# Layer 1 of a four-layer graph kernel in steps that mix several batches, with ones in the last feature's row and GpSimd taking two of VectorE's operations

### What is the reference?

```python
def layer_1(feat, adj, W, a_1, a_2, a_12, W_1, W_2):
    h = feat @ W
    logits = (h @ a_1).swapaxes(1, 2) + h @ a_2 + (h @ a_12) @ h.swapaxes(1, 2)
    e = where(adj > 0, leaky_relu(logits, 0.2), -9e15)
    attention = softmax(e, axis=-1)
    return elu(feat @ W_1 + (attention @ feat) @ W_2)

x = layernorm(x + layer_0(x, adj))
x = layernorm(x + layer_1(x, adj))   # the layer of the diff
x = layernorm(x + layer_2(x, adj))
x = layernorm(x + layer_3(x, adj))
```

### Which lines change?

Layer 1's steps are now numbered t, and on each engine a step takes the transposes of batch t, projections, logits and row maxima of t-1, the softmax and attention product of t-2, elu of t-3 and the normalization of t-4. The steps 17 to 19 alternate with the first graphs of layer 2. The last of the 128 feature rows of the transposed x holds ones; w12c and bil have the weights with that feature's row taken out of the others, so the term of a_2 comes with the u projection and the matmuls with wa2 are gone. GpSimd subtracts the row maximum ahead of one exponential over the batch, and adds x ahead of the statistics. The softmax's denominator comes from a column of ones beside y2. ScalarE, not VectorE, copies the transposed x.

```diff
-def later_layers(eng, layer1, layer2, layer3):
-    every_batch(eng, layer1, before=True, after=1)
+def later_layers(layer1, layer2, layer3):
+    for t in range(BATCHES + 1):
+        layer1(t)
     for t in range(-4, 0):
         layer2(t)
-    layer1(BATCHES + 1, 1, BATCHES // 2)
+    for t in range(3):
+        layer1(BATCHES + 1 + t)
+        layer2(t)
     two_layers(layer2, layer3)
...
-        w1_at = add(w1T[:], nat["L1_gnn_W"])
+        w1_at = add(w1T[:], nat["L1_gnn_W"], center[:])
+        for half in range(2):
+            add(w12c[:, cols(half)], center[:], w12[:, cols(half)])
...
-        add(bil[:], w1T[:], a12w[:], a12w_at)
+        add(bil[:, 0:D - 1], w1T[:], a12w[:, 0:D - 1], a12w_at)
+        add(bil[:, D - 1:D], w1T[:], a_cols[:, 1:2], w1_at)
-        add(wa2[:], w1T[:], a_cols[:, 1:2].broadcast_to([128, 128]), w1_at)
...
 GpSimd
-                norm_pool(pool, 1, b, s, turn)
+                b = t - 4
+                    norm_pow(pool, 1, b, b % 2, b // 2)
+                b = t - 1
+                    pool.wait_ge(sem("L1_max"), b + 1)
+                    nc.gpsimd.tensor_tensor(p, p, nm1[b % 2][:].unsqueeze(2).broadcast_to([128, G, N]), ALU.add)\
+                      .then_inc(sem("L1_less_max"), 1)
+                b = t - 3
+                    pool.wait_ge(sem("L1_elu"), b + 1)
+                    nc.gpsimd.tensor_tensor(yb[b % 2][:], elu[b % 2][:], x_of(b), ALU.add)\
+                      .then_inc(sem("L1_y_done"), 1)
+                b = t - 4
+                    norm_scale(1, b, b % 2, range(G))
...
 ScalarE
-                    for g in range(G):
-                        last = nc.scalar.activation(e1[1 - s][:, cols(g)], lk[1 - s][:, cols(g)], ACT.Exp,
-                                                    bias=nm1[1 - s][:, g:g + 1], accum_out=den1[1 - s][:, g:g + 1])
+                    nc.scalar.activation(e1[s][:], lk[s], ACT.Exp).then_inc(sem("L1_exp"), 1)
+                    nc.scalar.copy(xT[t % 2][0:D - 1, :], bank[0][0:D - 1, :]).then_inc(sem("L1_xT"), 1)
...
 VectorE
+            for s in range(2):
+                nc.vector.memset(v3(y2x[s][:], G)[:, :, D:D + 1], 1.0)
+                nc.vector.memset(xT[s][96:128, :], 1.0).then_inc(sem("ones_row"), 1)
-                    nc.vector.scalar_tensor_tensor(yb[s][:], elu[s][:], -1.0, x_of(b - 2), ALU.add, ALU.add)\
-                      .then_inc(sem("L1_y_done"), 1)
-                    nc.vector.tensor_copy(xT[1 - s][:], bank[0]).then_inc(sem("L1_xT"), 1)
-                    nc.vector.reciprocal(rd1[1 - s][:], den1[1 - s][:]).then_inc(sem("L1_rden"), 1)
+                    nc.vector.reciprocal(rd1[s][:].rearrange("p (i g) -> p i g", i=2), v3(pair[3], 2)[:, :, D:2 * D + 2:D + 1])\
+                      .then_inc(sem("L1_rden"), 1)
...
 TensorE
-                    for g in range(G):
-                        mm(bank[2][:, cols(g)], xT[s][:, cols(g)], wa2[:], start=False, stop=False)
-                        last = mm(bank[6][:, cols(g)], pT1[1 - s][:, cols(g)], y2[1 - s][:, cols(g)], start=True, stop=True)
+                        last = mm(z_of(g, D + 1), pT1[b % 2][:, cols(g)], y2x[b % 2][:, cols(g, D + 1)], start=True, stop=True)
```

More of the change, by code:

```diff
@@ L65, in every_batch @@
         body(b, b % 2, b // 2)
-def later_layers(eng, layer1, layer2, layer3):
-    every_batch(eng, layer1, before=True, after=1)
+def later_layers(layer1, layer2, layer3):
+    for t in range(BATCHES + 1):
+        layer1(t)
     for t in range(-4, 0):
         layer2(t)
-    layer1(BATCHES + 1, 1, BATCHES // 2)
+    for t in range(3):
+        layer1(BATCHES + 1 + t)
+        layer2(t)
     two_layers(layer2, layer3)
 def two_layers(layer2, layer3):
-    for t in range(GRAPHS):
+    for t in range(3, GRAPHS):
         layer2(t)
@@ L110, in build @@
         identb = sb("identb", [128, 128], BF16)
+        center = sb("center", [128, 128])
         headmask = sb("headmask", [128, HEADS])
@@ L137, in build @@
         w12 = sb("w12", [128, 2 * D])
+        w12c = sb("w12c", [128, 2 * D])
         w1T = sb("w1T", [128, 128])
@@ L142, in build @@
         wa1 = sb("wa1", [128, 128])
-        wa2 = sb("wa2", [128, 128])
         gT = {k: sb(f"gT_{k}", [128, 128]) for k in ("loop", "fwd", "bwd")}
@@ L185, in build @@
         rd1 = [sb(f"rd1{s}", [128, G]) for s in range(2)]
+        y2x = [sb(f"y2x{s}", [128, G * (D + 1)]) for s in range(2)]
         qT = [uT[s] for s in range(2)]
@@ L220, in y_of, with z_of, first_k, first_q @@
             return yb[b % 4 if L == 3 else b % 2]
+        def z_of(g, n):
+            return bank[6 + g // 2][:, g % 2 * (D + 1):g % 2 * (D + 1) + n]
+        def first_k(b):
+            return bank[1] if b < 0 else bank[7]
+        def first_q(b):
+            return bank[5] if b < 0 else bank[7]
         def early(t):
@@ L271, in prep_pe @@
                 need(pe, sem("prep"), max(after + 1, i - 3))
-                o = bank[4 + i % 4][:, 0:128]
+                o = bank[4 + i % 4][:, 0:dst.shape[-1]]
                 if rhs is None:
@@ L285, in build @@
         ga = sb("ga", [128, N], I32)[:]
-        gaf, gxT = yb[0][:, 0:N], xT[0][:, 0:D]
+        gaf, gxT = yb[0][:, 0:N], z1[0][:, 0:D]
         onehot = pT1[0][:, 0:2 * N]
@@ L559, in _ @@
             nc.gpsimd.memset(minus_one[:], -1.0)
+            nc.gpsimd.memset(center[:], 0.0)
             nc.gpsimd.memset(sel1[:], 0.0)
@@ L582, in _ @@
                 select(sel1[:].rearrange("p (h c) -> p h c", h=HEADS), [[-1, HEADS], [0, 128]], -32 * part - HEADS)
+            select(center[:], [[0, 128]], 1 - D, fill=-1.0)
+            select(center[:], [[-1, 128]], 0)
+            select(center[:], [[1, 128]], 2 - 2 * D, fill=0.0)
             nc.gpsimd.memset(ep[:], 0.0).then_inc(sem("pool_ready"), 1)
@@ L586, in _, with layer1 @@
             general_pool(pool)
-            def layer1(b, s, turn):
-                norm_pool(pool, 1, b, s, turn)
+            def layer1(t):
+                b = t - 4
+                if real(b):
+                    norm_pow(pool, 1, b, b % 2, b // 2)
+                b = t - 1
+                if real(b):
+                    p = v3(lk[b % 2], G)
+                    pool.wait_ge(sem("L1_max"), b + 1)
+                    nc.gpsimd.tensor_tensor(p, p, nm1[b % 2][:].unsqueeze(2).broadcast_to([128, G, N]), ALU.add)\
+                      .then_inc(sem("L1_less_max"), 1)
+                b = t - 3
+                if real(b):
+                    pool.wait_ge(sem("L1_elu"), b + 1)
+                    nc.gpsimd.tensor_tensor(yb[b % 2][:], elu[b % 2][:], x_of(b), ALU.add)\
+                      .then_inc(sem("L1_y_done"), 1)
+                b = t - 4
+                if real(b):
+                    norm_scale(1, b, b % 2, range(G))
             def layer2(t):
@@ L620, in layer3 @@
                     norm_scale(3, b - 3, (b - 3) % 2, (2, 3))
-            every_batch(pool, layer1)
-            two_layers(layer2, layer3)
+            later_layers(layer1, layer2, layer3)
         @block.scalar
@@ L685, in layer1 @@
                     need(act, sem("L1_logits_mm"), b - 1)
[L686 to L689, removed]
-                    for g in range(G):
-                        last = nc.scalar.activation(e1[1 - s][:, cols(g)], lk[1 - s][:, cols(g)], ACT.Exp,
-                                                    bias=nm1[1 - s][:, g:g + 1], accum_out=den1[1 - s][:, g:g + 1])
-                    last.then_inc(sem("L1_exp"), 1)
@@ L694, in layer1 @@
[L694 to L697, removed]
-                if real(b):
+                    nc.scalar.activation(uT[b % 2], bank[1], ACT.Identity, bias=wa1[:, 0:1]).then_inc(sem("L1_uT"), 1)
+                b = t - 2
+                if real(b):
+                    s = b % 2
+                    act.wait_ge(sem("L1_less_max"), b + 1)
+                    need(act, sem("L1_pT_mm"), b - 1)
+                    nc.scalar.activation(e1[s][:], lk[s], ACT.Exp).then_inc(sem("L1_exp"), 1)
@@ new lines, in layer1 @@
+                b = t - 3
+                if real(b):
+                    act.wait_ge(sem("L1_z"), b + 1)
+                    need(act, sem("L1_y_done"), b - 1)
+                    nc.scalar.activation(elu[b % 2][:], z1[b % 2][:], ACT.Relu, bias=minus_one[:], scale=-1.0).then_inc(sem("L1_neg"), 1)
+                b = t - 1
+                if real(b):
+                    act.wait_ge(sem("L1_logits_mm"), b + 1)
+                    need(act, sem("L1_leaky"), b - 1)
+                    nc.scalar.mul(small_t[b % 2][:], bank[2], ALPHA).then_inc(sem("L1_scaled"), 1)
@@ new lines, in layer1 @@
+                if real(t):
+                    act.wait_ge(sem("L1_xT_mm"), t + 1)
+                    need(act, sem("L1_xw_mm"), t - 1)
+                    if t == 0:
+                        act.wait_ge(sem("ones_row"), 2)
+                    nc.scalar.copy(xT[t % 2][0:D - 1, :], bank[0][0:D - 1, :]).then_inc(sem("L1_xT"), 1)
+                b = t - 2
+                if real(b):
```

(108 more changed lines are left out.)

### Where does the old version spend its time?

The page is one execution under the profiler, slowest core; times in us unless marked ns, Lnnn a source line. Parts: engine busy times, 40 slices in busy tenths (PEclk is TensorE's granted clock), DMA queues, the critical chain, the costliest instruction groups (busy, mean ns, idle before and its releaser), DMA issues.

```text
span 767.7 us, 17876 instructions
## 1 busy us (share of the span) xinstructions
PE 677.0 (88%) x6525; PEld 510.2 (66%) x6525; DVE 610.3 (80%) x1562; ACT 545.4 (71%) x949; POOL 448.4 (58%) x486
## 2 busy tenths in 40 slices
PE   3999599999669999999999998789999999999973
PEld 2787477777535666666666666667777777777752
DVE  3699568888847788888888887598888888888882
ACT  0555277777727877787777776388888888888882
POOL 5387413343335456656766666176777667776685
PEclk9999899999958999999999999899999999999996
DMA  8900000000000000000000000000000000000001
GB/s 229 272 2 1 1 1 1 2 1 2 1 0 1 2 1 2 2 1 2 2 2 2 2 1 2 1 2 1 16 15 22 24 15 17 15 22 23 15 15 42
DMA packets 28888, 14.94 MB, mean 19 GB/s; under 512 B 1920, under 2 KB 28800, under 8 KB 28800
## 3 DMA queue, kind: packets, MB, share of 16 engines
q1 hardware_dynamic: 25344, 12.59, 5.9%
q10 hardware_dynamic: 3456, 1.20, 0.7%
HBM read 9.59 MB, written 4.19 MB: 18 GB/s over the span
## 4 chain that ended last, share of the span: by engine, by line
PE 53%; DVE 20%; issue 10%; ACT 9%; POOL 4%; POOLq 2%; DMA 1%; DVEq 1%; ACTq 0%
PE pair L963 19%; PE pair L1091 5%; PE quad L1060 4%; ACT loopm L691 3%; PE pair L1152 3%; DVE arena L941 3%; DVE nmx L947 3%; PE pair L1071 3%; PE pair L1065 2%; PE pair L1029 2%; DVE bn L537 2%; DVE z L861 2%; PE pair L1077 2%; PE quad L1023 2%; POOL arena L608 2%
## 5 line engine op out<-in xcount | busy, mean ns | idle before, releaser
L594 POOL TENSOR_TENSOR arena<-arena,nmx 128x1024 f32<-128x1024 f32 x64 | 121.3, 1895 | 90.3 <-DVE nmx L887 88.6
L608 POOL TENSOR_TENSOR arena<-arena,nmx 128x1024 f32<-128x1024 f32 x64 | 121.3, 1895 | 81.3 <-DVE nmx L947 81.3
L963 PE MATMUL pair<-identf,arena 128*128 128x128 f32 x1088 | 151.6, 281 | 0.5 <-ACT arena L785 0.5
L506 POOL TENSOR_TENSOR ln<-ln,neghalf 128x4 f32<-128x4 f32 x64 | 66.1, 1033 | 131.1 <-DVE ln L546 131.1
L963 PEld LDWEIGHTS pair<-identf,arena 128*128 128x128 f32 x1088 | 117.7, 142 | 31.4 <-issue 30.3
L512 POOL TENSOR_SCALAR X<-yb,ln 128x128 f32<-128x128 f32 x256 | 111.8, 449 | 11.9 <-issue 11.9
L772 ACT ACTIVATE arena<-quad 128x1024 f32<-128x1024 f32 x64 | 66.1, 1033 | 31.2 <-PE quad L1142 31.2
L880 DVE TENSOR_TENSOR arena<-quad,mask 128x1024 f32<-128x1024 f32 x64 | 77.7, 1215 | 5.2 <-PE quad L1060 4.5
L887 DVE TENSOR_REDUCE nmx<-arena 128x8 f32<-128x1024 f32 x64 | 78.0, 1218 | 1.8
L947 DVE TENSOR_REDUCE nmx<-arena 128x8 f32<-128x1024 f32 x64 | 78.0, 1218 | 1.7
L941 DVE TENSOR_TENSOR arena<-quad,arena 128x1024 f32<-128x1024 f32 x64 | 77.6, 1212 | 0.2 <-issue 0.2
(11 more groups left out here) (193 smaller groups left out, 1447.8 us busy)
## 6 DMA issues: line engine op xcount, KB each, us to landing
X<-in_x SPq DMA_DIRECT2D x16, 256.0 KB, 6.1
arena<-in_adj SPq DMA_DIRECT2D x16, 256.0 KB, 6.6
out<-X SPq DMA_DIRECT2D x16, 256.0 KB, 2.3
nat_all<-in_L_gnn_W ACTq DMA_DIRECT2D x2, 64.0 KB, 4.8
w<-in_L_gnn_W ACTq DMA_DIRECT2D x2, 64.0 KB, 5.5
nat_all<-in_L_gnn_W_loop ACTq DMA_DIRECT2D x1, 64.0 KB, 2.7
nat_all<-in_L_gnn_Wg_loop ACTq DMA_DIRECT2D x1, 64.0 KB, 3.3
hg_bias<-in_L_gnn_b_loop ACTq DMA_DIRECT2D x1, 64.0 KB, 5.0
```

Of the source, the lines that this page charges most:

```text
L594: nc.gpsimd.tensor_tensor(v3(P2[t % 3], HEADS), v3(P2[t % 3], HEADS), nmx2[t % 2][:].unsqueeze(2).broadcast_to([128, HEADS, N]), ALU.add)\
L608: nc.gpsimd.tensor_tensor(v3(p, HEADS), v3(p, HEADS), nmx2[(t - 1) % 2][:].unsqueeze(2).broadcast_to([128, HEADS, N]), ALU.add)\
L963: last = nc.tensor.transpose(dst[:, cols(i)], src[:, cols(i)], identf[:])
```

### What were the times without the change?

| what | before |
|---|---|
| time, median of 3 runs | 769.99 us (769.66 to 771.23) |
| the profiled execution: its time, its span | 769.41 us, 767.7 us |
| PE, DVE, ACT, POOL busy in the span | 677.0, 610.3, 545.4, 448.4 us |
| first and last projection of layer 1 (L999), start | 90.9 us, 199.3 us |
| first score matmuls of layer 2 (L1060), start | 222.46 us |
| POOL add over 128x1024 in layer 2 (L594), mean of one | 1895 ns |
| POOL add over 128x512 in layer 3 (L615), on the chain | 1.25 us |

### What happened to the run time?

The edit saved 3.1% of the run time.

The changed kernel takes 746.18 us (median of 4 runs, 745.24 to 749.87) against 770.61 us for the kernel before in the same comparison: ratio 0.9687, 95% interval 0.9658 to 0.9716, so about 24 us or 3.1% less.

The account below looks back on a forecast made before the run. The prediction took layer 1 as bound by hand-overs with no engine full, afterwards mostly by PE. 770 - 20 (steps) - 5 (passage into layer 2) + 1 (ahead of layer 1) = 746 us, 8 in 10 between 738 and 755 us.

Parts of the forecast that it names:

- three terms: Layer 1's fifteen step distances save 20 us, layer 1's end among layer 2's first graphs saves 5, extra preparation costs 1.
- ring of hand-overs: Layer 1 before: 7.23 us steps pass through exponentials, transposes, attention product, z, elu and back to ACT; no engine full.
- The step of 5.9 us: Layer 1 after: 5.5 us of PE work plus 0.4 us waiting per step, saving 15 x 1.33 = 20 us.
- Two terms for other engines: Layer 1's work per step after the change: VectorE comes to 4.8 us, GpSimd to 4.9 us.
- Ahead of layer 1: Before layer 1 starts: two more weight products and four memsets cost about 1 us.
- The passage into layer 2: Between layers 1 and 2: layer 1's last steps stand among layer 2's first graphs, 5 us saved, nothing given back.
- The way to the other side: Layer 1: GpSimd's subtraction before the exponential could stall each step, 7.6 us a step, about 775 us; chance of slower 0.04.

### Why was the prediction nearly on the time, and which of its terms were off?

The prediction was 746 us (738 to 755) and the kernel takes 746.18 us. The mechanism was the one given, but to be this near was luck: three terms were off and made up for each other. The steps saved 1.8 us less than forecast, the start 3.3 us more, and the passage with what follows it 1.3 us less.

**What limited layer 1 before: right.** The prediction read the steps of 7.23 us as a ring of hand-overs in which no engine is full. With the wa2 matmuls left out of the kernel before, the time stayed at 771.01 us against 770.05 us, and the chain still ran exponentials, transposes, logits, attention product, z, elu, u, at 7.23 us.

**The main cause of the gain.** The new order takes that ring apart: most operands come from a batch that was worked on a step earlier. With the new order and the new passage into layer 2, but the work of old put back, the kernel took 758.33 us, 11.7 us less than before, with steps of 6.45 us in which PE went from matmul to matmul without a wait. In its trace the 15 steps save 8.3 us and the passage 5.6 us; 2.3 us are lost elsewhere. Only on top of that does the saved and moved work count, another 12 us: from that kernel's trace to the one of the kernel after, 9.9 us in the steps, 3.7 us at the start and 1.8 us in the passage, less 2.7 us behind it. Taken away one at a time from the kernel after, the saved wa2 matmuls are worth 5.5 us (751.57 us with their work put back) and the add of x on GpSimd 6 us (752.05 us with it back on VectorE). These two are not to be added up, since PE and VectorE are both nearly full. The single exponential with its subtraction on GpSimd has no price of its own: no run puts it back alone, in either order.

**The step of 5.9 us: near, but 18.2 us saved and not 20.** It was put together from 5.5 us of work on PE and 0.4 us of waiting. The work was right: with the work of the wa2 matmuls put back PE was full at 6.36 us a step, 0.89 us of it these matmuls (forecast at 1.1 us), which leaves 5.47 us. The distances between the u matmuls of the kernel after are 5.67 and 7.27 us, then eight of about 5.86 us and five of about 6.01 us. The second one is most of the miss, 1.4 us over the forecast. ScalarE loads a table there ahead of layer 1's first exponential, and PE waits for it (start us, length us, engine line operation, and in brackets the wait):

```profile
96.41 1.28 ACT L720 ACT_TABLE_LOAD   x1
97.71 0.63 ACT L720 ACTIVATE loopm<-work 128x512 f32<-128x512 f32 x1
...
98.39 0.66 PE L1009 MATMUL pair<-identf,loopm 128*128 128x128 f32 x4 [0.78 <-ACT loopm L720]
```

The kernel before has the same load of 1.28 us at 99.57 us, in a step of 7.19 us that is no longer than the others. Its own first distance was 6.82 us, which takes another 0.4 us from the saving.

Two terms for other engines were wrong, VectorE's most: 4.8 us forecast and 5.8 us measured (busy 19.27 of 20 us, steps of 6.02 us). The timeline of the kernel after shows why (start us, length us, engine line operation); first GpSimd, then VectorE:

```profile
144.43 1.28 POOL L621 TENSOR_TENSOR yb<-elu,X 128x512 f32<-128x512 f32 x1
145.69 1.90 POOL L528 TENSOR_SCALAR X<-yb,ln 128x128 f32<-128x128 f32 x4
...
144.74 1.25 DVE L888 TENSOR_SCALAR mask<-arena 128x512 bf16<-128x512 int32 x1
145.91 0.86 DVE L553 BATCH_NORM_STATS2 bn<-yb 128x6 f32<-128x128 f32 x4
```

The mask operation starts while GpSimd's add of x runs, and ends 0.28 us after the add has ended at 145.71 us: 1.25 us for what took 0.42 us. GpSimd was mis-sized in the same way, 4.9 us forecast and 5.5 us measured (18.32 of 20 us): its subtraction takes 1.42 us beside VectorE's elu, where half of layer 2's 1.9 us had been put in. In the eight steps of 5.86 us this cost nothing against the forecast. That the two fuller engines make the last five steps 0.15 us longer is likely, as the exponential waits there for the subtraction and the subtraction for VectorE's maxima, but no run shows it.

**Ahead of layer 1: the sign was wrong.** The prediction charged 1 us for two more weight products and four memsets. With them in place the transposes of batch 0 do come later, at 87.23 us instead of 85.87 us. But it overlooked that batch 0's transposed x, copied by VectorE before, stood behind VectorE's preparation of layer 3's weights. The chains of waits show it, before first (start us, length us, what):

```profile
88.99 0.17 DVE wh_w L433
...
90.13 0.70 DVE xT L852
...
90.88 2.07 PE quad L999 x2
```

and the kernel after:

```profile
87.23 0.67 PE quad L1009 x4
...
87.93 0.59 ACT xT L736
...
88.56 2.08 PE quad L1047 x2
```

On ScalarE the copy starts as soon as the transposes are done. The u matmul comes 1.3 us after them instead of 5.0 us, and layer 1 starts 2.3 us earlier, not 1 us later. With the old work put back in the new order, the transposes also started at 87.17 us, but the copy on VectorE at 91.51 us, and the u matmul at 92.25 us: the 3.7 us belong to the engine of the copy.

**The passage into layer 2: more saved, and some given back.** Forecast were 5 us saved and nothing given back. From the last u matmul to the first scores of layer 2 the kernel saves 7.4 us, and 5.6 us of that are already there with the old work put back in the new order. But layer 2 then takes 2.7 us longer from its first to its last scores, and 1.0 us more are lost up to the end; net 3.7 us. That layer 1's last elu, statistics and normalization now stand among layer 2's first graphs is not enough to explain the 2.7 us, since with the same order and the old work this stretch is only 0.6 us longer than before. What makes up the rest stays open.

**The way to the other side** was that GpSimd's subtraction, between maximum and exponential, would stall every step and make it 7.6 us, and the kernel 775 us. (That sum left out the prediction's own 5 us for the passage and 1 us ahead of layer 1; with them it is about 772 us.) It came partly true, at a small price. Between 120 and 180 us ScalarE waited for the subtraction 2.5 us in all, in six of some ten steps: 0.26 us before the exponential at 144.50 us, in a step that stayed at 5.86 us, and up to 0.5 us in each of the last five steps, of 6.0 us.

### What carries over to other kernels?

Before counting the work that a change saves, follow the chain through one step: if it runs around several engines and none is full, taking work off an engine that already waits is worth nothing (here 771.0 against 770.1 us), and the first thing to change is the order, so that each engine works on a batch whose operands were ready a step ago. Work that stands in the ring itself, as the exponentials here, may be another matter; that was not tried. Once the order is loose, the step comes close to what the fullest engine has to do, and the same matmuls are worth 5.5 us. When work moves to GpSimd, look at what VectorE runs at that moment and price both as they collide, and look at what the first instance of a moved operation was queued behind.

### What did the runs show of the hardware?

VectorE and GpSimd hold each other up in some pairs of operations and not in others. The mask (tensor_scalar, 128x512, int32 to bf16, both in SBUF) took 0.42 us before and in the two kernels in which GpSimd doesn't add x, and 1.24 us beside that add. With the work of the wa2 matmuls put back into the kernel after, the mask met the same add later and took less: it started 0.65 us after the add, took 0.90 us, and again ended 0.28 us after it. VectorE's own add of x (two fp32 operands in SBUF) took 0.70 us alone and 1.34 us beside GpSimd's subtraction. The smallest case is a tensor_scalar of 128x4 on VectorE in the kernel after, beside layer 2's subtraction on GpSimd (timeline: start us, length us, engine line operation):

```profile
205.00 1.96 DVE L562 TENSOR_SCALAR ln<-mv 128x4 f32<-128x4 f32 x1
205.03 1.90 POOL L630 TENSOR_TENSOR arena<-arena,nmx 128x1024 f32<-128x1024 f32 x1
```

It takes 0.16 us in the median and here as long as the GpSimd operation, and layer 2's third graph waits behind it on VectorE. The other way round, GpSimd's subtraction took 1.04 us at 100.35 us, when VectorE was idle, and 1.42 us beside VectorE's elu, which has two operands in SBUF. Row maxima (0.69 us), statistics (0.28 us) and the z operation with one operand in PSUM (0.34 us) kept their times.

The Trainium skill, SBUF — State Buffer, section "Who interferes with whom", says that the two engines share a pair of SBUF ports under an exclusive lock, that a VectorE operation takes it when it has two SBUF inputs (against a GpSimd operation that reads SBUF) or runs in a two-port mode, as copies, casts and tensor_scalar can, and that the later one waits for the whole of the earlier. This case's traces agree: the mask ended 0.28 us after the add that it met, whether it had started 0.31 or 0.65 us after it.

The Trainium skill, Perfetto Trace Analysis, section "Optimizing Scalar/DVE Operations", warns that moving work between GpSimd and VectorE "might not help" because of that port. Here it helped, by 6 us of 752 (746.2 against 752.1 us), though VectorE's mask gave back 0.83 us of each step.

PE's clock in the passage: from 184 to 190 us PE is busy only 3.24 of 6 us, at full clock, waiting for ScalarE's copies and exponentials; then the granted clock is 0.62 from 190 to 192 us and 0.50 from 192 to 196 us, the lower of the two levels (1.2 and 2.4 GHz). The attention product of the last batch (L1076, eight pieces) takes 2.09 us there, at 192.5 us, and 1.05 us at 147.5 us. So the passage into layer 2 still holds a stretch at the lower clock: 0.76 on average from 180 to 200 us, as it was from 200 to 220 us before.
